# Pair products of a recommendation tower: pairs of fields 0 to 7 as row steps, full inner steps, a ring of tiles, and GpSimd summing rows

### What is the reference?

```python
e = jnp.stack([tbl_0[ids[:, 0]], ..., tbl_39[ids[:, 39]]], axis=1)   # 2048 x 40 x 64
viW = jnp.einsum('bpd,pde->bpe', e[:, i_idx, :], W)                  # W: 780 x 64 x 64
z = jnp.einsum('bpe,bpe->bp', viW, e[:, j_idx, :])                   # 2048 x 780
h = jnp.concatenate([z, dense_ctx], axis=1)                          # 16 dense numbers
h = jnp.maximum(h @ W_top1 + b_top1, 0.0)                            # 512
h = jnp.maximum(h @ W_top2 + b_top2, 0.0)                            # 256
y = h @ W_top3
```

### Which lines change?

Pairs among fields 0 to 7 become row steps too (tiles 0 and 1, each cut into runs of fields); free quarters of inner steps hold pairs with fields 8 and 9 (tile 4, the `HUB`, with a copy `emb_swap` whose halves are exchanged). A chunk then has 124 inner and 72 row steps; each inner step has four sums, in two groups of `zacc` instead of three. Row weights get a ring of their own, `emb` is a ring of 14 tile pairs instead of two sets of 10, `row_sums` has two sets, and the turning of the row sums is done in two parts. From step 275 on every fourth remaining row is summed by GpSimd in six halvings. Gather times, tower visits and the order of ScalarE's row sums (`make_room`) are set anew.

```diff
-ROW_TILES = list(range(FT, T))
-ROW_REST = 0
+ROW_REST = 4
-VECTOR_EVERY = 6
-VECTOR_SPACE = 8
+VECTOR_EVERY = 5
+VECTOR_SPACE = 10
+POOL_RING = 2
+POOL_EVERY = 4
-SLOT = 5
+SLOT = 4
-Z_FIRST = (0, 66, 130)
+PIECE_RING = 3
+HUB = FT
+SWAP = T
+EMB_RING = 14
...
+def make_columns():
+    columns = []
+    for t in range(HUB + 1, T):
+        new = [("col", k, t) for k in range(HUB + 1, t)]
+        if t % 4 == 3:
+            first = len(columns) % 2
+            s = t - 3
+            own = s == HUB
+            halves = [("half", s, s + 1 if own else HUB, HUB), ("half", s + 2, SWAP, SWAP)]
...
+            hubs = [("hub",) + x + y for x, y in zip(low, high)]
+            new = new[:first] + halves + hubs + new[first:]
+        columns += new
+    return columns
...
+RUNS = {0: (((6, 0, 5), (4, 5, 6), (6, 6, 8)), ((7, 0, 6), (5, 6, 8))),
+        1: (((4, 0, 4), (2, 4, 5), (0, 5, 6), (2, 6, 8)), ((5, 0, 4), (3, 4, 6), (1, 6, 8)))}
+AGAINST = {0: range(FF), 1: [f % FT for f in range(FF)]}
+ROW_TILES = list(range(FT, T)) + [0, 1]
...
+ROW_STEPS = [("row", t, s) for t in [1, 0] + ROW_TILES[:-2] for s in range(SUB)]
...
-        for halves in (((0, 1), (1, 0)),) if step[0] == "half" else (((0, 0), (0, 1)), ((1, 0), (1, 1))):
+        for halves in (((0, 0), (0, 1)), ((1, 0), (1, 1))):
             k = count[g]
             count[g] += 1
-            for h, e in halves:
-                if g < LAST_GROUP:
-                    sums.append((h, e, e, k % TILES, k // TILES))
-                else:
-                    sums.append((h, e, 0, 2 * e + k % 2, k // 2))
+            sums += [(h, e, e, k % TILES, k // TILES) for h, e in halves]
...
     for at in TOP_STEPS:
-        on_vector.update([x for x in rows if x <= at and x // N == at // N][-VECTOR_RING:])
+        on_vector.update([x for x in rows if x < at and x // N == at // N][-VECTOR_RING:])
+    others = [x for x in rows if x >= POOL_FROM and x not in on_vector]
+    on_pool = set(others[POOL_EVERY - 1::POOL_EVERY])
...
+            def reduce_row(at):
...
+                for i, width in enumerate(LEVELS):
+                    if i:
+                        pool.wait_ge(halved, r * (len(LEVELS) - 1) + i)
+                    last = i == len(LEVELS) - 1
+                    to = row_sums[:, c % 2, s, q:q + 2 * FF].unsqueeze(2) if last else x[:, :, 0:width]
+                    nc.gpsimd.tensor_tensor(to, x[:, :, 0:width], x[:, :, width:2 * width], ALU.add
+                                            ).then_inc(rows_reduced_p if last else halved, 1)
...
+                if step[0] == "row":
+                    for h in (0, 1):
+                        half = slice(h * DIM, (h + 1) * DIM)
+                        for (at, first, end), g in itertools.product(runs_of(step[1])[h], range(TILES)):
+                            samples_of = slice(step[2] * P + g * TILE, step[2] * P + (g + 1) * TILE)
+                            places = slice(first * DIM, end * DIM)
+                            last = nc.tensor.matmul(u[g * TILE:(g + 1) * TILE, b, h, places],
+                                                    emb[half, emb_at(c, at // 2), samples_of],
+                                                    row_weights[half, x % PIECE_RING, places], start=True, stop=True)
+                    last.then_inc(u_ready, 1)
+                    return
```

More of the change, by code:

```diff
@@ L45 @@
 TOP_GROUPS = M1 + M2 + 1
-TOP_EVERY = 6
+TOP_FIRST = 16
+TOP_EVERY = 19
+TURN_LAG = 6
+HOLD = 2
 TRANSPOSE_LEAD = 2
[L50 to L54, removed]
+LANDING = (9, 17, 16, 16)
+FIRST_PART = 40
+FIRST_STEPS = 2
+CHUNK_STEPS = {1: (115, 3.9), 2: (276, 4.9), 3: (472, 4.9)}
+POOL_FROM = 275
 def pair(i, j):
     return i * FIELDS - i * (i + 1) // 2 + (j - i - 1)
[L61 to L71, removed]
-        if t % 4 == 3:
[L73 to L78, removed]
-    for m in range(len(columns) + 1):
[L80 to L96, removed]
@@ new lines, in banks_of, with moving, fields_of @@
+def banks_of(step):
+    return (step[1], step[1] + 1) if step[0] == "half" else (HUB, HUB) if step[0] == "hub" else (step[2], step[2])
+def moving(step, h, e):
+    if step[0] == "half":
+        return step[1] + h if h != e else step[2 + h]
+    return step[1 + 2 * h + e] if step[0] == "hub" else step[1]
+def fields_of(step, h, e):
+    return field(moving(step, h, e), h), field(banks_of(step)[h], e)
+RUNS = {0: (((6, 0, 5), (4, 5, 6), (6, 6, 8)), ((7, 0, 6), (5, 6, 8))),
+        1: (((4, 0, 4), (2, 4, 5), (0, 5, 6), (2, 6, 8)), ((5, 0, 4), (3, 4, 6), (1, 6, 8)))}
@@ new lines, with runs_of, row_pairs @@
+AGAINST = {0: range(FF), 1: [f % FT for f in range(FF)]}
+ROW_TILES = list(range(FT, T)) + [0, 1]
+def runs_of(t):
+    return RUNS[t] if t in RUNS else tuple(((2 * t + h, 0, FF),) for h in (0, 1))
+def row_pairs(t):
+    out, seen = [], set()
+    for runs in runs_of(t):
+        for at, first, last in runs:
+            for f in AGAINST.get(t, range(FF))[first:last]:
+                new = f != at and (at, f) not in seen and (f, at) not in seen and (t not in RUNS or f < at or f == at + 1)
+                seen.add((at, f))
+                out.append((at, f) if new else None)
+    return out
@@ new lines, in tiles_used @@
+def tiles_used(step):
+    if step[0] == "two":
+        return tiles_used(step[1]) + tiles_used(step[2])
+    if step[0] == "row":
+        return sorted({at // 2 for runs in runs_of(step[1]) for at, _, _ in runs})
+    tiles = {*banks_of(step), *(moving(step, h, e) for h in (0, 1) for e in (0, 1))}
+    return sorted({HUB if t == SWAP else t for t in tiles})
+COLUMN_STEPS = make_columns()
+ROW_STEPS = [("row", t, s) for t in [1, 0] + ROW_TILES[:-2] for s in range(SUB)]
+N_COLUMNS = len(COLUMN_STEPS)
@@ new lines, with make_whole, make_first @@
+PARTS = 2
+def make_whole():
+    steps, rows = [], list(ROW_STEPS)
+    every = (N_COLUMNS - ROW_REST) / len(rows)
+    for m, step in enumerate(COLUMN_STEPS):
+        while rows and m >= (len(ROW_STEPS) - len(rows)) * every:
+            assert max(tiles_used(rows[0])) <= max(max(tiles_used(x)) for x in COLUMN_STEPS[:m + 1])
+            steps.append(rows.pop(0))
+        steps.append(step)
+    assert not rows
+    return steps
+def make_first():
+    steps = []
+    for q in range(PARTS):
+        twos = [("two", *COLUMN_STEPS[m:m + 2], q) for m in range(0, N_COLUMNS, 2)]
+        rows = [("row", x[1], q * SUB // PARTS + x[2] // PARTS) for x in ROW_STEPS if x[2] % PARTS == 0]
+        mixed = []
+        if q == 0:
+            for i in range(EARLY // 2 + 1):
+                now = [x for x in rows if max(tiles_used(x)) // 2 <= i]
+                ready = [x for x in twos if max(tiles_used(x)) // 2 <= i]
+                rows, twos = rows[len(now):], twos[len(ready):]
+                mixed += spread(ready, now)
+        steps += mixed + spread(twos, rows)
+    return steps
@@ L129, with spread @@
+def spread(columns, rows):
+    every = (len(columns) + 1) / (len(rows) + 1)
+    out = []
+    for m in range(len(columns) + 1):
+        count = len(rows) if m == len(columns) else min(len(rows), int((m + 1) / every))
+        out += rows[sum(x[0] == "row" for x in out):count]
+        out += columns[m:m + 1]
+    return out
+WHOLE = make_whole()
+FIRST = make_first()
 N = len(WHOLE)
@@ L174, with column_of, slot_of, make_pieces @@
 STREAMS = stream(CHUNKS - 1, 0) + 1
[L177 to L201, removed]
+WSLOTS = N_COLUMNS // SLOT
+assert WSLOTS * SLOT == N_COLUMNS
+def column_of(c, n):
+    return len(parts(c)) * COLUMNS[c].index(n) % N_COLUMNS
+def slot_of(c, n):
+    return stream(c, part_of(c, n)) * WSLOTS + column_of(c, n) // SLOT
+def make_pieces():
+    out = []
+    for c in range(CHUNKS):
+        for n in ROWS[c]:
+            x = stream(c, part_of(c, n)), STEPS[c][n][1]
+            if x not in out:
+                out.append(x)
+    return out
+PIECES = make_pieces()
+PIECE = {x: i for i, x in enumerate(PIECES)}
+def piece_of(c, n):
+    return PIECE[stream(c, part_of(c, n)), STEPS[c][n][1]]
+SLOT_DONE = {slot_of(c, n): c * N + n for c in range(CHUNKS) for n in COLUMNS[c]}
+PIECE_DONE = {piece_of(c, n): c * N + n for c in range(CHUNKS) for n in ROWS[c]}
+def make_loads():
+    out = [(SLOT_DONE.get(x - WRING, -1), 2 * x / WRING, "slot", x) for x in range(STREAMS * WSLOTS)]
+    out += [(PIECE_DONE.get(x - PIECE_RING, -1), 2 * x / PIECE_RING - 1, "piece", x) for x in range(len(PIECES))]
+    return [x[2:] for x in sorted(out)]
+LOADS = make_loads()
+Z_FIRST = (0, P // 2)
+assert Z_FIRST[1] % (SUMB * PARTS) == 0
 def group_at(m):
@@ L277 @@
 assert len(TOPS) == TOP_GROUPS
[L280 to L283, removed]
 def make_needs():
@@ L296, with make_emb_last, emb_at, emb_before @@
 NEEDS = make_needs()
[L299 to L309, removed]
-    return out
[L313 to L320, removed]
-        on_vector.update([x for x in rows if x <= at and x // N == at // N][-VECTOR_RING:])
[L322 to L329, removed]
+def make_emb_last():
+    out = {}
```

(165 more changed lines are left out.)

230 lines of the change are left out of this document (125 added, 105 removed).

### What does the profiler show before the change?

How to read it: one execution, slowest core, us unless ns; L and a number is a source line. 1 busy time by engine, 2 the same in 40 slices (tenths; PEclk the granted TensorE clock), 3 DMA queues, 4 the chain that set the end, 5 groups by cost and what they waited for, 6 DMA issues and landing times.

```text
span 1202.0 us, 51200 instructions
## 1 busy us (share of the span) xinstructions
PE 1146.5 (95%) x20872; PEld 514.2 (43%) x20872; DVE 986.3 (82%) x860; ACT 837.8 (70%) x6434; POOL 604.7 (50%) x646
## 2 busy tenths in 40 slices
PE   2599999999999999999999999999999999999998
PEld 1356666666533433333344343333334434344333
DVE  0489998999678888999967888989977889999960
ACT  0379887998465676898855556798954667689971
POOL 7775666776664466677655565666765200000000
PEclk9999999999999999999999999999999999999999
DMA  4244444444422223322322323232232212211101
GB/s 141 61 126 134 116 132 129 138 129 116 119 61 81 81 73 95 81 72 71 105 66 70 86 64 97 79 82 79 72 81 67 68 56 72 73 57 47 47 2 49
DMA packets 54548, 101.39 MB, mean 84 GB/s; under 512 B 14564, under 2 KB 14564, under 8 KB 54312
## 3 DMA queue, kind: packets, MB, share of 16 engines
q1 hardware_dynamic: 29808, 67.52, 17.5%
q0 software_dynamic: 20480, 21.01, 9.0%
q10 hardware_dynamic: 4024, 9.58, 2.6%
HBM read 98.05 MB, written 0.01 MB: 82 GB/s over the span
## 4 chain that ended last, share of the span: by engine, by line
PE 69%; ACT 11%; DVE 9%; issue 7%; POOL 4%; DMA 1%; DVEq 0%
PE u L797 28%; PE zacc L812 14%; PE u L793 13%; ACT row_prod L622 10%; PE u L847 8%; DVE prod L722 6%; PE u L766 3%; POOL gathered L554 2%; PE u L850 2%; DVE row_prod L690 2%; POOL first_fields L554 1%; DVE row_sums L732 1%; ACT emb L581 1%; PE u L853 0%; DVE row_prod_v L690 0%
## 5 line engine op out<-in xcount | busy, mean ns | idle before, releaser
L622 ACT ACTIVATE row_prod<-row_prod 128x64 f32<-128x64 f32 x3168 | 757.6, 242 | 85.3 <-DVE row_prod L690 85.2
L722 DVE TENSOR_TENSOR prod<-u,emb 128x1024 f32<-128x1024 f32 x544 | 640.4, 1215 | 94.9 <-PE u L797 94.6
L554 POOL DMA_INDIRECT gathered<-tbl,index x512 | 483.1, 944 | 278.3 <-issue 145.6
L622 ACT ACTIVATION_READ_ACCUMULATOR row_prod<-row_prod 128x1 f32 x3168 | 596.9, 188 | 0.0
L797 PE MATMUL u<-emb,weights 64*32 64x512 f32 (+1 forms) x10880 | 570.1, 510 | 9.2 <-ACT emb L581 3.5
L797 PEld LDWEIGHTS u<-emb,weights 64*32 64x32 f32 x10880 | 224.8, 107 | 273.6 <-issue 130.1
L812 PE MATMUL zacc<-prod,band 64*32 64x512 f32 (+1 forms) x5240 | 313.0, 505 | 0.0
L793 PE MATMUL u<-weights,emb 64*32 64x512 f32 x4096 | 297.0, 595 | 4.4 <-ACT emb L581 3.2
L690 DVE TENSOR_TENSOR row_prod<-u,first_fields 128x1024 f32<-128x1024 f32 x198 | 241.4, 1219 | 68.6 <-PE u L793 67.9
L812 PEld LDWEIGHTS zacc<-prod,band 64*32 64x32 f32 x5240 | 121.3, 107 | 135.0 <-issue 116.5
L554 POOL DMA_INDIRECT first_fields<-tbl,index x128 | 120.9, 945 | 61.1 <-issue 34.6
(11 more groups left out here) (20 smaller groups left out, 84.2 us busy)
## 6 DMA issues: line engine op xcount, KB each, us to landing
weights<-w_pairs SPq DMA_DIRECT2D x205, 320.0 KB
gathered<-tbl,index POOLq DMA_INDIRECT x512
w12s<-w_top ACTq DMA_DIRECT2D x16, 448.0 KB, 3.5
first_fields<-tbl,index POOLq DMA_INDIRECT x128
w12s<-w_top ACTq DMA_DIRECT2D x8, 256.0 KB, 2.7
index<-ids SPq DMA_DIRECT2D x1, 280.0 KB, 8.9
z<-dense ACTq DMA_DIRECT2D x4, 32.0 KB, 2.3
y<-h ACTq DMA_DIRECT2D x4, 2.0 KB
```

What stands on the lines that cost most here:

```text
L554: pool.indirect_dma_start(out=to, out_offset=None, in_=tables[2 * t + e], in_offset=bass.IndirectOffsetOnAxis(ap=index[:, col:col + 1].bit ...
L622: last = nc.scalar.activation(x, x, ACT.Copy, accum_out=row_sums[:, s, q:q + 1])
L722: nc.vector.tensor_tensor(result, products, x, ALU.mult).then_inc(prod_ready, 1)
```

### How fast was the old version?

| | |
|---|---|
| time, median of 3 runs (lowest to highest) | 1201.74 us (1200.82 to 1201.91) |
| the profiled execution: its time; its span in the profile | 1203.81 us; 1202.0 us |
| TensorE matmuls busy | 1146.5 us (95%) |
| VectorE busy | 986.3 us (82%) |
| ScalarE busy | 837.8 us (70%) |
| GpSimd busy | 604.7 us (50%) |
| chain that ended last, TensorE / ScalarE / VectorE / issue | 69% / 11% / 9% / 7% |
| bytes moved by DMA | 101.39 MB |
| granted TensorE clock, mean | 0.997 |

### What happened to the run time?

The kernel now needs 2.4% less time.

The time went from 1201.93 to 1173.15 us, a ratio of 0.9759 with a 95% interval of 0.9747 to 0.9771. That is 29 us faster; the forecast was 1178 us, within 1152 to 1205.

What follows compares the result with a forecast made beforehand. TensorE was taken to bound the kernel after the start: 45 us of units less 26 us for short runs gives minus 19, waits minus 5, so 1202 - 19 - 5 = 1178 us. Range 1152 to 1205 us; faster 0.80.

Steps and rivals of the forecast that it cites:

- Who paces: After the start TensorE sets the pace: busy 198 of 200 us in the third chunk, VectorE 166, ScalarE 126.
- The units that go, 45 us: On TensorE, 258 units a chunk instead of 271: 13 x 0.86 us x 4 chunks takes away about 45 us.
- The short runs, 26 us back: Eight new row steps a chunk, cut into 5 or 7 runs, about 1.65 us each, give back 26 us.
- The waits, 5 us: Held ScalarE sums, the tile ring and GpSimd's quarter of rows shorten stretches like 580 to 591 us by perhaps 5 us.
- The strongest way to the other side: Short matmuls cost far more than 1.65 us, GpSimd's halvings hold up gathers and product ring: 1212 us; slower 0.15.

### Why was the prediction right, and what it had wrong?

**The main cause.** The kernel is faster because TensorE, which paces it, has 13 fewer units of work in each of the four chunks, 258 instead of 271; a unit is eight matmuls, one on each tile of the array, and takes 0.86 us. Put back into the new kernel as repeated matmuls, and nothing else changed, these units took 36 us (1209.1 against 1173.15). The row steps cut into short runs give back 10 us: with whole runs in their place the kernel took 1163.2 us. Minus 36 and plus 10 make minus 26 of the measured minus 29. The other 3 us are a remainder that no run isolates, and prices found one at a time need not add. One other part has a price only in the kernel before: transposing tiles later behind their gathers gave 7 us there (1194.5 us), and its share in the new kernel is not known.

**The condition.** The gain is kept only because GpSimd sums 38 rows. The new steps turn inner work of TensorE into 32 more rows to sum. ScalarE takes about 3.8 us for one (85 of its instructions last 10.19 us, and a row has 32, 16 activations and 16 reads of the sum). Without GpSimd the kernel took 1198.0 us, with 227 rows on ScalarE instead of the 198 of the kernel before, 112 us more of ScalarE work, and with ScalarE busy for all of the last 60 us of the second chunk. Neither part is the gain by itself: the new kernel without GpSimd's rows gains 4 us, and GpSimd's rows in the old order, with a place less in the ring of weights, cost 33. The Trainium skill, TensorEngine Tiling (Array Packing), section PSUM Bottleneck, says that tiling speeds up TensorE but not the emptying of PSUM, which may become the bottleneck. No run here shows that: what empties PSUM after the steps is VectorE's product, and VectorE is busy for 173 of 200 us in the third chunk of the new kernel, while ScalarE's row sums, which ran short, read `row_prod` in SBUF.

Point by point:

- *Who paces.* The forecast said TensorE, after the start. The runs agree, in the first chunk too, where the units put back cost 9.1 us. That this chunk gained only 1.5 us has another reason, which the trace shows and no run isolates. At its 60th product the new kernel is 4.8 us ahead (121.6 against 126.4 us), at its 80th 1.9 us behind (154.7 against 152.8). Between them the chain runs through GpSimd's gathers for the second half of the samples. TensorE waits 5.0 us for gathered tiles, 3.4 us at once, and then works at the lower clock for almost 7 us; the kernel before has neither. From 120 to 160 us in the new kernel, then 150 to 157 us in the new kernel and in the kernel before:

```profile
PE u L981 <- DMA gathered<-tbl,index: 5.0, 2, 3.4
150.00:157.00 7.00, 6.19 (x98) 2.84 (x106) 2.44 (x3) 0.60 (x1) 5.18 (x6) 0.52 0.15 28
150.00:157.00 7.00, 6.91 (x208) 4.18 (x196) 6.36 (x6) 6.41 (x51) 4.72 (x5) 1.00 0.59 166
```

- *The units that go, 45 us.* Their number was right, and so was their size on TensorE. Put back they cost 36 us. VectorE did not hide the missing 9 us. Some 6 of them are a cost that the kernel meets only without the units: 4 us into the third chunk TensorE then waits 3.2 us for GpSimd's last row and has a granted clock of 0.57 for 7 us (3 us lost, an estimate). In the rest of that chunk, where neither kernel has such a wait, 12 units cost 10.3 us, their full size.
- *The short runs, 26 us back.* This was the term sized worst: it is 10 us. On TensorE a step takes about 1.45 to 1.5 us, where the forecast had 1.65, so that 19 to 20 us would go instead of 26. The second chunk gave back none of its share, because its start is paced by ScalarE: the chain goes through 7.6 us of row sums and a copy of the first chunk's turned row sums, which ends 23 us behind the end of the first chunk with short runs and with whole ones. The other three chunks gave 3.7, 4.2 and 3.0 us of some 4.7 each. A difference on the pacing engine was taken at full size in every chunk, without asking where another engine sets the time.
- *The waits, 5 us.* As a remainder they are 3 us. But GpSimd's rows stood in this term as a small help, and they decide whether there is a gain at all: 25 us. The forecast counted what VectorE and TensorE would do and never set ScalarE's new rows, 112 us of work without GpSimd, against its time. The place of the tower was not seen either: put nine steps away from the transposes, with all else kept, it costs 8 us. Holding ScalarE's sums back is worth 2 us at most.
- *The strongest way to the other side,* 1212 us by costly short matmuls and late gathers, did not come true: the short matmuls took 1.5 us a step. Its second half is real in another kernel: GpSimd's rows in the old order of work made TensorE wait for gathered tiles and for GpSimd's last sums.

So that the total came out near, 24 us forecast against 29 measured, is partly luck: 9 us too much for the units and 16 us too much for the runs cancel in part.

### What carries over to other kernels?

When work moves off the pacing engine, count what the new form asks of every engine behind it, by stretch: here 112 us more for ScalarE ate nearly all of it, though ScalarE's share of the span had been only 70%. Price a unit by putting it back or taking it out on the chip: the units gave 36 of 45 us, the shorter row steps 10 of some 19. Then look chunk by chunk where the rest went, before it is put down to the second engine: here it went into a wait that only the faster kernel meets, and into a stretch that a third engine paces. An engine that issues gathers in order is no free summer: try its load in the order of work it will have, since in the old order it cost more than it gave.

### What did the runs show of the hardware?

In the new kernel TensorE's clock falls behind each of its two waits of over 3 us after the first 60 us. One is that of 3.4 us at 147 us, the other one of 3.2 us at 588 us, for GpSimd's last row of the second chunk. Behind the latter the clock falls from 2.4 to 1.2 GHz. Wait and window (L1051 turns the row sums):

```profile
PE u L1051 <- POOL row_sums L747: 3.2, 1, 3.2
```

```profile
591.00:598.00 7.00, 6.76 (x64) 3.06 (x68) 1.12 (x1) 3.85 (x18) 5.33 (x7) 0.57 0.13 26
```

The chain at that place:

```profile
591.24 1.94 PE u L1051 x8
593.18 1.89 PE zacc L1037 x16
595.07 2.75 PE u L1023 x32
```

Eight transposes take 1.94 us instead of 1.02, a unit of sums 1.89 instead of 0.86. The granted clock is 0.57 for 7 us, where the kernel before had 1.00 in the same stretch. The Trainium skill, TensorE: Matmul & The Clock Gate, section What's actually happening, says that the gate leaves 1.2 or 2.4 GHz and nothing between; durations that about double agree. By mean granted clocks of 0.988 and 0.997 the profiled new kernel stands some 28 us at the low level and the old one 7 (one less the mean, times two, times the span). Of the 28 us some 13 lie in the first 60 us (granted clock 0.89), where TensorE has little work, and some 13 behind the two waits. As work takes twice as long there, these cost about 6 us, an estimate, and that much of the change's gain is lost. Other executions of the new kernel had 0.988 to 0.994, and those of the kernel before beside the experiments 0.990 to 1.000, so the two kernels differ less in this than the two profiles.

Cutting a row step into 20 or 28 matmuls of 64 to 384 columns, each on a tile of one half of the array, instead of 8 of 512 columns, does not make it twice as long: about 1.5 us against 0.86. The chain shows matmuls of the next unit among the last ones of such a step.

A group of sums that fills only half of a unit's tiles saves little: in the kernel before twelve such groups in chunks 2 to 4, with 8 instructions instead of 16, took 0.84 us in the median, from the end of one operation of TensorE to the end of the next, against 0.86 for a full one. So the half-empty ones could be counted as units.

GpSimd's first halving, 128x512, takes 1291 ns and its six together 3.7 us with the waits between them. That is nearly as long as ScalarE's row of 3.8 us, where VectorE's one reduction takes 1.2 us.
